# Moving the softmax, ranks and scatters of a block ten chunks back, and its skip activations ahead, in a GNN layer with routed experts

## The edit

Softmax (its logit sum, comparison, tanh and exponentials), rank products, positions and scatters of blocks 0 to 14 run ten chunks later; those of block 15 keep their place, but for positions, tables, scatter and zero rows, which move by one chunk. The skip activations of each block but the first run four chunks earlier, in front of the block's end. Block 0's load of x is issued ahead of chunk 32, as soon as the setup has read the buffer, and its skip activations follow chunks 34 and 35.

```diff
-ACT_SKIP = 0
+ACT_SKIP = -4
...
-DVE_POS = 40
-DVE_TAB = 41
+DVE_POS = 41
+DVE_TAB = 42
...
-POOL_PUT = 41
+POOL_PUT = 42
...
-SP_ZERO = 44
+SP_ZERO = 45
+LATE = 10
...
+def late_at(t, off):
+
+    b = block_at(t, off + LATE)
+    if b is not None and b < BLOCKS - 1:
+        return b
+    b = block_at(t, off)
+    return b if b == BLOCKS - 1 else None
+
+
+def closed(q, off):
+
+    return CHUNKS * PART_BLOCKS[q][1] + off + (LATE if q < PARTS - 1 else 0)
...
+            last = max(n for n in range(UNITS) if n % XB == 0)
+            sp.wait_ge(su_xn, (last + 1) * 2)
+            sp.wait_ge(su_xn_pool, (last + 1) * 2)
+            nc.sync.dma_start(xb[:, 0], x[:, 0]).then_inc(xs_in, 16)
 
             for t in range(CHUNKS, END):
                 if t < TICKS:
                     load(t)
-                if t == CHUNKS + CPU:
-                    sp.wait_ge(su_xn, UNITS * 2)
-                    sp.wait_ge(su_xn_pool, UNITS * 2)
-                    nc.sync.dma_start(xb[:, 0], x[:, 0]).then_inc(xs_in, 16)
...
-                    e = t - (CHUNKS * hi + SP_ZERO)
+                    e = t - closed(q, SP_ZERO)
...
-                b = block_at(t, POOL_PUT)
+                b = late_at(t, POOL_PUT)
...
-                    b = block_at(t, ACT_SKIP + k // 2)
+                    b = 0 if t == CHUNKS + 2 + k // 2 else block_at(t, ACT_SKIP + k // 2)
...
-                b = block_at(t, ACT_TANH)
+                b = late_at(t, ACT_TANH)
...
-                b = block_at(t, DVE_S1)
+                b = late_at(t, DVE_S1)
...
-                b = block_at(t, DVE_EQ)
+                b = late_at(t, DVE_EQ)
...
-                b = block_at(t, DVE_S3)
+                b = late_at(t, DVE_S3)
...
-                b = block_at(t, DVE_POS)
+                b = late_at(t, DVE_POS)
...
-                    i = t - (CHUNKS * hi + DVE_TAB)
+                    i = t - closed(q, DVE_TAB)
...
-                b = block_at(t, PE_RANK)
+                b = late_at(t, PE_RANK)
```

## The program it belongs to

```python
# x: 8192 x 128, adj: 8192 x 8192
Xn = layernorm(x)
agg = relu((adj @ Xn) @ W_agg)
s = sigmoid(w)[:, None]
x = x + s * agg + (1 - s) * Xn                 # called x1 below
H = gelu(layernorm(x) @ W1 + b1)               # 8192 x 512
probs = softmax(H @ Wg + bg)                   # 8 experts
e = argmax(probs)
out = x + probs[e] * (H @ Wd[e] + bd[e])       # per row
```

## Baseline

| what | value |
|---|---|
| three runs, median (lowest to highest) | 1040.2 us (1038.56 to 1040.35) |
| the profiled execution, its span | 1038.92 us, 1037.1 us |
| mean granted TensorE clock | 0.993 |
| busy: TensorE, VectorE, ScalarE, GpSimd | 988.3, 778.4, 677.7, 296.8 us |
| TensorE busy from 438 to 491 us | 51.92 of 53 us |
| TensorE busy from 606 to 665 us | 53.38 of 59 us |
| TensorE busy from 730 to 790 us | 60.00 of 60 us |
| one high half (ScalarE), one low half (VectorE) | 1060 ns, 1220 ns |

### Profiler output for the unedited kernel

One profiled execution on the slowest core, in us unless ns is written; L12 is line 12 of the kernel. 1 busy time (PEld: TensorE's weight loads), 2 busy tenths in 40 slices (PEclk: granted clock), 3 DMA queues, 4 the chain that ended last, 5 costly groups with the idle time before them and its releaser, 6 DMA issues.

```text
span 1037.1 us, 14914 instructions
## 1 busy us (share of the span) xinstructions
PE 988.3 (95%) x4704; PEld 761.7 (73%) x4704; DVE 778.4 (75%) x1375; ACT 677.7 (65%) x856; POOL 296.8 (29%) x278
## 2 busy tenths in 40 slices
PE   5979999999999999999999998999999999998996
PEld 2438777777777777777777775778887778787996
DVE  4748787878788888888888878786976978555443
ACT  1237868686868677777777774876767686644442
POOL 7951030403030302121121202051410404055565
PEclk9999999999999999999999999999999999999999
DMA  9999989898989897979898988998897989452520
GB/s 357 362 341 355 353 292 366 297 371 290 380 276 391 262 403 265 405 260 397 272 373 283 362 283 320 348 338 302 274 352 251 346 323 350 161 147 93 147 73 25
DMA packets 100382, 307.15 MB, mean 296 GB/s; under 512 B 14113, under 2 KB 26788, under 8 KB 100306
## 3 DMA queue, kind: packets, MB, share of 16 engines
q1 hardware_dynamic: 92160, 289.84, 77.9%
q0 software_dynamic: 6560, 16.08, 4.2%
q10 hardware_dynamic: 1586, 0.29, 0.2%
HBM read 290.87 MB, written 16.33 MB: 296 GB/s over the span
## 4 chain that ended last, share of the span: by engine, by line
PE 75%; DVE 15%; DMA 4%; ACT 2%; issue 2%; ACTq 1%; DVEq 0%; POOL 0%; SPq 0%; POOLq 0%
PE agg L772 50%; PE hb L803 9%; DVE a_lo L556 9%; PE yb L883 6%; PE agg L783 4%; DMA raw<-in_adj 3%; ACT a_hi L472 2%; PE hb L838 2%; PE tb L816 1%; PE tb L793 1%; PE lb L847 1%; DVE st L682 1%; DMA rows_i<-in_rowid 1%; DMA xb<-in_x 1%; DVE rec L678 1%
## 5 line engine op out<-in xcount | busy, mean ns | idle before, releaser
L556 DVE TENSOR_TENSOR a_lo<-raw,a_hi 128x1024 fp32r<-128x1024 f32 x480 | 578.7, 1220 | 145.7 <-ACT a_hi L472 143.5
L472 ACT ACTIVATE a_hi<-raw 128x1024 fp32r<-128x1024 f32 x480 | 505.8, 1060 | 186.2 <-PE agg L772 113.1
L772 PE MATMUL agg<-a_hi,xw_hi 128*128 128x512 f32 x960 | 393.2, 410 | 24.9 <-DVE a_lo L556 24.7
L772 PE MATMUL agg<-a_lo,xw_hi 128*128 128x512 f32 x960 | 379.6, 395 | 0.0
L772 PE MATMUL agg<-a_hi,xw_lo 128*128 128x512 f32 x960 | 379.3, 395 | 0.0
L772 PEld LDWEIGHTS agg<-a_hi,xw_hi 128*128 128x128 f32 x960 | 180.7, 188 | 96.1 <-DVE a_lo L556 48.5
L772 PEld LDWEIGHTS agg<-a_hi,xw_lo 128*128 128x128 f32 x960 | 180.6, 188 | 44.2
L772 PEld LDWEIGHTS agg<-a_lo,xw_hi 128*128 128x128 f32 x960 | 180.9, 188 | 36.6 <-issue 0.2
L431 POOL TENSOR_TENSOR veps<-mv,eps 128x4 f32<-128x4 f32 x16 | 16.4, 1025 | 611.2 <-DVE mv L687 611.2
L446 POOL DMA_INDIRECT records<-rec,pos_b x64 | 114.1, 1783 | 24.5 <-issue 17.4
L548 ACT ACTIVATE eh<-hb,b1c 128x512 f32<-128x512 f32 x80 | 54.4, 687 | 54.7 <-PE hb L803 33.3
(11 more groups left out here) (129 smaller groups left out, 704.9 us busy)
## 6 DMA issues: line engine op xcount, KB each, us to landing
raw<-in_adj SPq DMA_DIRECT2D x512, 512.0 KB, 5.3
xb<-in_x SPq DMA_DIRECT2D x22, 256.0 KB, 6.5
recs<-records SPq DMA_DIRECT2D x40, 132.0 KB, 4.2
raw<-records SPq DMA_DIRECT2D x40, 132.0 KB, 2.4
recs<-in_x SPq DMA_DIRECT2D x10, 256.0 KB, 6.0
records<-zrec SPq DMA_DIRECT2D x16, 132.0 KB, 2.6
wd<-in_Wd POOLq DMA_DIRECT2D x4, 512.0 KB, 12.9
records<-rec,pos_b POOLq DMA_INDIRECT x64
```

The costliest lines, as they stand in the source:

```text
L472: nc.scalar.activation(a_hi[:, t % RING], raw[:, t % RAW], ACT.Copy).then_inc(adj_hi, 1)
L556: nc.vector.tensor_tensor(a_lo[:, t % RING], raw[:, t % RAW], a_hi[:, t % RING].bitcast(F32), ALU.subtract).then_inc(adj_lo, 1)
L772: mm = nc.tensor.matmul(agg[B % 2][:], wt[:, j, :], a[:, t % RING, q, :], start=(j == 0 and n == 0), stop=(j == TILES - 1 and n == 2))
```

## Timing with the edit

The edit saved 1.2% of the run time.

The changed kernel takes 1026.18 us (median of 4 runs, 1025.52 to 1027.66) against 1039.99 us (median of 4): 13.8 us less, ratio 0.9877 with a 95% interval of 0.9861 to 0.9894. The profiled execution's span fell from 1037.1 to 1024.8 us.

The account below looks back on a forecast made before the run. TensorE was taken to bound the main loop, busy for nearly all of a 53 us block. The sum was 1040.2 - 3.5 (start) - 5.5 (block edges) + 0.5 (tail), about 1031.7 us, range 1024 to 1039.

Parts of the forecast that it names:

- Start: At block 0's load of x: ScalarE's wait goes, TensorE takes a chunk at about 80.4 instead of 83.2 us; gain 3.5 us.
- Block edges: After each block's end: exponentials and ranks leave VectorE's crowded part; 0.7 us for each of eight undisturbed edges, some 5.5 us.
- The prediction's 0.3 us: TensorE's idle time left per block edge, instead of 1.1 us, from adding up durations over chunks 37 to 52.
- Blocks 8 to 10: From 491 to 665 us, where raw-chunk waits reach TensorE: scatters ten chunks later may help or hurt; nothing counted.
- Blocks beside expert groups: Where groups run beside blocks: TensorE never waits, so nothing to win.
- The rival: Behind the normalisation: late steps free raw slots late, fourteen edges lose 0.6 us each, about 1045 us; chance of slower 0.07.
- the last stretch: In the tail: the last block's positions come one chunk later, costing under 1 us, entered as 0.5 us.

## Looking back

### Why the prediction held for the total and missed in its parts

**The main cause** of the 13.8 us is the work that left VectorE's crowded stretch behind a block's end: TensorE's waits for VectorE's low halves ahead of its first products fell from 24.7 to 4.8 us. With softmax, ranks and scatters ten chunks later and nothing else changed, the kernel took 1028.87 us against 1038.83. With only the skip activations ahead it took 1039.65, with only block 0's x and skip rows moved 1038.73, with only the scatters late 1039.43: each alone is zero within its interval. So what gained is the later softmax, ranks and positions, and not the scatters that went with them. The other 2 to 3 us between the full change and its softmax part are not clear of the intervals; the shorter start of its profiled execution (2.4 us) may be part of them.

**Start, forecast 3.5 us.** The step was that the wait for x goes and the raw chunks behind it are nearly in time. They were not: with this part alone the kernel's time changed by -0.2 us, with an interval from -1.5 to +1.1. TensorE's idle time was 6.53 us in that profile (of the slowest of its ten executions; 4.48 in that of the full change), since ScalarE waited 3.00 and 2.59 us for raw chunks where it had waited 7.93 us for x. Nor is the shorter start of the full change sure: with x first, block 0's logits began at 124.91, 125.82 and 128.68 us in three kernels, with the old start at 126.44 to 127.68 us in five. The failing step is the reading of one wait for a raw chunk at 78.13 us as the only limit; the two chunks before it had simply arrived unseen while ScalarE stood still. A wait that ends last hides how late the next one is. The size was also set higher than the prediction's own two times give: about 83.2 less about 80.4 us is 2.8 us, not 3.5. And the wait was laid to expert weights sharing the queues; they are issued by GpSimd and the raw chunks by SyncE, and what the profiles show full is the DMA engines under both, with a busy share of 1.00 from 66 to 76 us before the change and 1.01 after.

**Block edges, forecast 0.7 us for each undisturbed one** (its own 1.1 less 0.3 us would be 0.8). Measured 0.82 (53.10 to 52.28 us). The direction held: exponentials and positions out of the late stretch, TensorE's visible wait down to 0.23 us per edge. But the stock that was forecast from was too small. With nothing but exponentials, positions, tables and scatters late, blocks took 51.4 us: before the change an edge lost at least 1.7 us, not the 1.1 us that the gaps between matmuls showed. The waits of the weight loads told more: 3.0 us for low halves in that stretch before the change, 0.5 us in the kernel with 51.4 us. The Trainium skill says in "Perfetto Trace Analysis", Identifying the Most-Contended Engine, that pipelined TensorE instructions look smaller in a trace, so that the busy share of matmuls does not tell how close a kernel is to its peak, and points to the busy share of weight loads among others. The trace agrees: per block, matmul rows covered 52.03 of 53.10 us before and 51.41 of 51.41 us in that kernel, 2% more of the time although the block had become 3.2% shorter; weight loads covered 40.26 us and 40.44 us, 75.8% and 78.7%.

**What the change gave away there.** The prediction saw that logits and comparison (1.3 us) ran in free time and now fall right behind the normalisation, and left 0.3 us idle for it. Together with tanh and the rank products they cost 0.9 us per block: putting these four back brought blocks from 52.3 to 51.4 us and the kernel from 1028.87 to 1017.74 us, so half of the 1.7 us was lost by moving too much. The prediction's 0.3 us is the term that was mis-sized: it counted gaps between matmuls, and these did come out at 0.23 us. Which of the four weighs was not separated; VectorE's two are those on the engine that TensorE waits for.

**Blocks 8 to 10, forecast nothing.** They gave 6.4 us. Of this 2.5 us are three more edges at 0.82 (one of them may be the last of the eight that were forecast). More than half of the rest lies in block 10 (59.42 to 56.25 us; 59.1 to 62.4 us in three other kernels whose softmax and positions had stayed). When block 9 ends, the tables of the first ten blocks are built by VectorE as well; before, this ran from 623.25 to 634.41 us between low halves, inside the crowded stretch, while ScalarE waited 13.8 us for raw chunks; after, these waits are 11.3 us, and TensorE's for low halves fell from 5.6 to 1.9 us. The prediction had not noticed that the tables move too. How much of the gain is theirs and how much that of the shorter waits for raw chunks was not separated, and is not shown. Moving the scatters' traffic does not explain it: with the scatters alone late that block took 60.1 us.

**Blocks beside expert groups, forecast nothing to win.** It did not think of a loss, and there was one: block 13's logits to block 14's took 67.25 us, against 61.65 us before and 63.27 to 64.32 us in three other kernels whose softmax and positions had stayed, so about 3 to 5.6 us. Block 13's record scatters, held back until the late positions were known, kept an expert group's last output scatters waiting in GpSimd's order; the next group's read of records waited for these, and raw loads stood behind that read in SyncE's order, which was silent for 11.1 us (6.9 us before the change). ScalarE then waited 5.20 us for a raw chunk and TensorE 3.84. With that block's scatters put behind the output scatters, TensorE's wait was 1.36 us and the block 62.91 us instead of 67.25, with a silence of 5.8 us. The Trainium skill, "DMA: Bandwidth & Descriptors", Anatomy of one DMA — SWDGE (gpsimd) path, says that the DMA engines do not wait on semaphores; the wait is made by the sequencer that issues. The trace agrees, here for SyncE: no raw load was issued between 862.33 and 873.43 us, while the read ahead of them was held.

**The rival** that late steps would free raw slots too late, at 0.6 us per edge, did not appear in undisturbed blocks: ScalarE's waits for raw chunks around the edge near 447 us went from 4.8 to 3.9 us, and blocks became shorter. With the softmax part alone they were 5.6 us, and the block was as short.

So the total of 1031.7 us was 5.5 us above the measured 1026.18. That it lay so near is in part luck, since misses cancelled. In the two profiles, gains of 6.4 us in blocks 8 to 10 and 1.4 us in blocks 11 to 13 were missing and so was the loss of up to 5.6 us beside block 13; the start gave 2.4 us of the 3.5; and the last stretch, forecast half a microsecond worse, came out 1.6 us better, which is inside the 129.2 to 132.2 us that it took in the three kernels whose softmax and positions had stayed.

### What to carry to other kernels

When an engine is late only for a stretch, find which small steps run in its free time and which in the crowd, and move only the latter: here moving the free ones along, with tanh and the rank products, cost as much as it gained. Look for a stall of TensorE in the waits of its weight loads, and size it by the period from block to block: the gaps between matmuls showed 1.1 us, the weight loads' waits 3.0 us, and the period gave back 1.7 us. After moving work of a queue that issues transfers, look at what now stands behind it: a wait in an in-order queue stops everything after it, also loads that stand behind it and do not depend on it.

### What was not expected of the hardware

- After 3.84 us without a product beside block 13, TensorE's granted clock in the stretch from 878 to 888 us was 0.83, and until 882.2 us products of 512 columns followed one another every 0.43 us instead of 0.23: the lower of its levels, 1.2 of 2.4 GHz. After the 1.36 us wait of the kernel with block 13's scatters moved, the granted clock was 1.00 from 830 to 893 us.
- A VectorE step on 128x32 values mostly costs 0.20 to 0.23 us from start to start in the chain of the softmax, against 1.14 us for a low half of 128x1024: five such steps weigh like one chunk's low half. The seven steps of logits and comparison, 1.31 us, are VectorE's share of what cost 0.9 us per block when it ran at the wrong place.
